# Final attention by query tile in one order over all batches, and the routing's page step and last plan at other units

## What was changed

The final attention becomes one order over the 32 query tiles of all batches. In step n every engine works on the scores of tile n, the turn n + 4 (of the next batch), the exponentials' turn and split of tile n - 1; TensorE weighs tile n - 2, and VectorE writes the result of tile n - 3. `p2T` holds two tiles in place of four. The turned banks are numbered in the order in which they are now used. The gathers of q, k and v wait separately for their buffers, and the values are split behind tile 1 of their batch. In the routing, "start" (the matmul over page counts on TensorE and its copy on VectorE) stands at unit 23 in place of 22 for batches 1 to 6; the last batch's plan has every step but "start" one unit earlier ("start" stays at 14), and its scatters stand at 18, 19 and 24 to 27 in place of 19 to 27.

```diff
--- before.py
+++ after.py
@@ -86,9 +86,9 @@
         self.d = {node: [("node",)], start: [("start",)], pos: [("pos",)]}
 
 
-ROUTES = {"batch": Route(14, 16, 18, 19, 20, 21, 22, 23, 27, {}),
-          "last": Route(7, 9, 10, 11, 12, 13, 14, 16, 18,
-                        {19: (0, 1), 20: (2,), 21: (3,), 22: (4,), 23: (5,), 24: (6, 7), 25: (8, 9), 26: (10,), 27: (11,)}),
+ROUTES = {"batch": Route(14, 16, 18, 19, 20, 21, 23, 23, 27, {}),
+          "last": Route(6, 8, 9, 10, 11, 12, 14, 15, 17,
+                        {18: (0, 1, 2), 19: (3, 4), 24: (5, 6), 25: (7, 8), 26: (9, 10), 27: (11,)}),
           "tail": Route(0, 1, 2, 3, 4, 5, 6, 7, 8, {})}
 LATE_AT = 0
 BIAS_AT = (24, 25, 26, 27)
@@ -1493,7 +1493,7 @@
             qkT = sb3("qkT", [P, 2, 2, 2, KC, N], F32R)
             v2 = sb3("v2", [P, 2, 2, T, D], F32R)
             p2 = sb3("p2", [P, 2, T, N])
-            p2T = sb3("p2T", [P, 2, T, N], F32R)
+            p2T = sb3("p2T", [P, 2, 2, N], F32R)
             res = sb3("res3", [P, 2, T, D])
             nmax, nmaxs = sb3("nmax", [P, 2, T]), sb3("nmaxs", [P, 2, T])
             sums, rs2 = sb3("sums", [P, 2, T]), sb3("rs2", [P, 2, T])
@@ -1508,16 +1508,18 @@
             sum_done, y_full, y_done = sem3("sum_done"), sem3("y3_full"), sem3("y3_done")
 
 
-            UNITS_H = 8
+            LAST, RESULT_LAG = T * B, 3
+
+            H_ORDER = [("turn", n) for n in range(T)]
+            for n in range(LAST + 1):
+                H_ORDER += [("turn", n + T)] if n + T < LAST else []
+                H_ORDER += [("p", n - 1)] if n > 0 else []
+            H_NUMBER = {key: n for n, key in enumerate(H_ORDER)}
 
             def h_number(b, key):
 
                 kind, n = key
-                if b == 0 and kind == "turn":
-                    return n
-                if kind == "turn":
-                    return 4 + UNITS_H * (b - 1) + n
-                return 4 + (UNITS_H * b + 4 if b < B - 1 else UNITS_H * b) + n
+                return H_NUMBER[kind, T * b + n]
 
             def h_slot(b, key):
                 return ps[:, 3 + h_number(b, key) % 3, :]
@@ -1551,10 +1553,13 @@
             @block.gpsimd
             def _(pool):
                 for b in range(B):
-                    if b >= 2:
-                        pool.wait_ge(h_full, h_number(b - 2, ("turn", 3)) + 1)
-                        pool.wait_ge(v_done, b - 1)
                     for r in range(BR):
+                        if b >= 2 and r == 0:
+                            pool.wait_ge(h_full, h_number(b - 2, ("turn", 1)) + 1)
+                        if b >= 2 and r == 1:
+                            pool.wait_ge(h_full, h_number(b - 2, ("turn", 3)) + 1)
+                        if b >= 2 and r == 2:
+                            pool.wait_ge(v_done, b - 1)
                         for t in range(T):
                             n = T * b + t
                             pool.indirect_dma_start(rows[:, b % 2, r, t, :], None, sorted_out,
@@ -1579,21 +1584,29 @@
                     act.activation(p2[:, b % 2, t, :], x_slot(b, t), ACT.Exp, bias=nmaxs[:, b % 2, t:t + 1], scale=SCALE2,
                                    accum_out=sums[:, b % 2, t:t + 1]).then_inc(x_done, 1)
 
-                for n in range(4):
-                    turned(0, n)
-                for b in range(B):
+                def weights(b, t):
+                    if T * b + t >= 2:
+                        act.wait_ge(y_full, T * b + t - 1)
+                    high(b, ("p", t), p2T[:, 0, t % 2, :])
+
+                def values_high(b):
                     act.wait_ge(gathered[2][b % 2], 16 * T * (b // 2 + 1))
                     if b >= 2:
                         act.wait_ge(y_full, T * (b - 1))
                     act.activation(v2[:, b % 2, 0, :, :], rows[:, b % 2, 2, :, :], ACT.Copy).then_inc(v_high, 1)
-                    for t in range(T):
-                        if b + 1 < B:
-                            turned(b + 1, t)
+
+                for n in range(T):
+                    turned(0, n)
+                for n in range(LAST + 1):
+                    b, t = divmod(n, T)
+                    if n + T < LAST:
+                        turned(b + 1, t)
+                    if n > 0:
+                        weights(*divmod(n - 1, T))
+                    if n < LAST:
                         exps(b, t)
-                    for t in range(T):
-                        if b > 0 and t == 0:
-                            act.wait_ge(y_full, T * b)
-                        high(b, ("p", t), p2T[:, 0, t, :])
+                        if t == 1:
+                            values_high(b)
 
 
             @block.vector
@@ -1616,25 +1629,37 @@
                     dve.tensor_scalar(nmaxs[:, b % 2, t:t + 1], nmax[:, b % 2, t:t + 1], SCALE2, None,
                                       ALU.mult).then_inc(x_max, 1)
 
-                for n in range(4):
-                    turned(0, n)
-                for b in range(B):
-                    for t in range(T):
-                        maxima(b, t)
-                        if b + 1 < B:
-                            turned(b + 1, t)
+                def weights(b, t):
+                    low(b, ("p", t), p2T[:, 1, t % 2, :], p2T[:, 0, t % 2, :])
+
+                def values_low(b):
                     dve.wait_ge(v_high, b + 1)
                     low_part(dve, v2[:, b % 2, 1, :, :], rows[:, b % 2, 2, :, :], v2[:, b % 2, 0, :, :]).then_inc(v_done, 1)
-                    dve.wait_ge(x_done, T * (b + 1))
-                    dve.reciprocal(rs2[:, b % 2, :], sums[:, b % 2, :]).then_inc(sum_done, 1)
-                    for t in range(T):
-                        low(b, ("p", t), p2T[:, 1, t, :], p2T[:, 0, t, :])
-                    dve.wait_ge(sum_done, b + 1)
-                    dve.wait_ge(res_loaded[b % 2], 16 * (b // 2 + 1))
-                    for t in range(T):
-                        dve.wait_ge(y_full, T * b + t + 1)
-                        dve.scalar_tensor_tensor(out=res[:, b % 2, t, :], in0=y_slot(b, t), scalar=rs2[:, b % 2, t:t + 1],
-                                                 in1=res[:, b % 2, t, :], op0=ALU.mult, op1=ALU.add).then_inc(y_done, 1)
+
+                def result(b, t):
+                    if t == 0:
+                        dve.wait_ge(x_done, T * (b + 1))
+                        dve.reciprocal(rs2[:, b % 2, :], sums[:, b % 2, :]).then_inc(sum_done, 1)
+                        dve.wait_ge(sum_done, b + 1)
+                        dve.wait_ge(res_loaded[b % 2], 16 * (b // 2 + 1))
+                    dve.wait_ge(y_full, T * b + t + 1)
+                    dve.scalar_tensor_tensor(out=res[:, b % 2, t, :], in0=y_slot(b, t), scalar=rs2[:, b % 2, t:t + 1],
+                                             in1=res[:, b % 2, t, :], op0=ALU.mult, op1=ALU.add).then_inc(y_done, 1)
+
+                for n in range(T):
+                    turned(0, n)
+                for n in range(LAST + RESULT_LAG):
+                    b, t = divmod(n, T)
+                    if n < LAST:
+                        maxima(b, t)
+                    if n + T < LAST:
+                        turned(b + 1, t)
+                    if 0 < n <= LAST:
+                        weights(*divmod(n - 1, T))
+                    if n < LAST and t == 1:
+                        values_low(b)
+                    if n >= RESULT_LAG:
+                        result(*divmod(n - RESULT_LAG, T))
 
 
             @block.tensor
@@ -1672,21 +1697,21 @@
                         pe.wait_ge(y_done, T * b + t - 1)
                     pe.wait_ge(v_done, b + 1)
                     pe.wait_ge(h_done, h_number(b, ("p", t)) + 1)
-                    product(pe, y_slot(b, t), [(both(p2T, t, tiles(j)), both(v2[:, b % 2], j, slice(0, D)))
+                    product(pe, y_slot(b, t), [(both(p2T, t % 2, tiles(j)), both(v2[:, b % 2], j, slice(0, D)))
                                                for j in range(T)]).then_inc(y_full, 1)
 
-                for n in range(4):
+                for n in range(T):
                     turn(0, n)
-                for b in range(B):
-                    for t in range(T):
+                for n in range(LAST + 2):
+                    b, t = divmod(n, T)
+                    if n < LAST:
                         scores(b, t)
-                        if b + 1 < B:
-                            turn(b + 1, t)
-                    turn_p(b, 0)
-                    for t in range(T):
-                        if t + 1 < T:
-                            turn_p(b, t + 1)
-                        weigh(b, t)
+                    if n + T < LAST:
+                        turn(b + 1, t)
+                    if 0 < n <= LAST:
+                        turn_p(*divmod(n - 1, T))
+                    if n >= 2:
+                        weigh(*divmod(n - 2, T))
 
 
 def constants():
```

## The computation

```python
def _fff(x, node_w, node_b, w1, b1, w2, b2):
    for _ in range(DEPTH):                      # 4 decisions, 16 leaves
        score = einsum('nd,nd->n', xf, node_w[cur]) + node_b[cur]
        cur = 2 * cur + 1 + (score >= 0)
    ...                                         # two layers of the token's own leaf

def _L0_ffn_ref(x, ...):                        # x is (8, 512, 256)
    q, k, v = _fff(x, q_...), _fff(x, k_...), _fff(x, v_...)
    attn = softmax(einsum('bqd,bkd->bqk', q, k) * 256 ** -0.5, axis=-1)
    return einsum('bqk,bkd->bqd', attn, v)

x = x + _L0_xattn_ref(_layernorm(x), ctx_1024, ...)
x = x + _L0_ffn_ref(_layernorm(x), ...)
```

## The kernel as it stood

| | |
|---|---|
| time, median of 3 runs | 1409.95 us (1407.97 to 1410.48) |
| profiled execution: time, span | 1408.57 us, 1406.8 us |
| PE / DVE / ACT / POOL busy over the span | 88% / 62% / 50% / 38% |
| first gather of the final attention starts | 1215.6 us |
| 1275 to 1300 us (25 us): PE, DVE, ACT, POOL busy | 20.09, 13.28, 8.63, 14.41 us |
| granted TensorE clock, 1250 to 1375 us, by stretches of 25 us | 0.95, 0.93, 0.93, 0.93, 0.94 |

### Profiler output for the unedited kernel

The page is one execution under the profiler, slowest core; times in us unless marked ns, Lnnn a source line. Parts: engine busy times, 40 slices in busy tenths (PEclk is TensorE's granted clock), DMA queues, the critical chain, the costliest instruction groups (busy, mean ns, idle before and its releaser), DMA issues. The chain is left out here.

```text
span 1406.8 us, 22955 instructions
## 1 busy us (share of the span) xinstructions
PE 1231.4 (88%) x8307; PEld 649.5 (46%) x8307; DVE 872.5 (62%) x1371; ACT 708.5 (50%) x1490; POOL 528.7 (38%) x864
## 2 busy tenths in 40 slices
PE   5799998997999999999989999998878999577777
PEld 4233353353435434433543543353235656366676
DVE  5776675876777676777767777767232333245663
ACT  3066654655555565555556556655603444233442
POOL 3313111351424234242424414333616665565550
PEclk9589999999999999999999999999998999779998
DMA  3872572753255054233505515240309988443440
GB/s 112 104 240 58 113 199 98 136 106 128 37 66 140 1 68 90 84 49 54 140 1 71 110 61 67 37 124 1 136 30 351 275 246 262 145 119 107 135 139 31
DMA packets 125329, 157.17 MB, mean 112 GB/s; under 512 B 13249, under 2 KB 105889, under 8 KB 124705
## 3 DMA queue, kind: packets, MB, share of 16 engines
q1 hardware_dynamic: 115184, 129.47, 38.1%
q0 software_dynamic: 9216, 25.18, 6.4%
q10 hardware_dynamic: 816, 1.05, 0.2%
HBM read 59.31 MB, written 58.33 MB: 84 GB/s over the span
## 5 line engine op out<-in xcount | busy, mean ns | idle before, releaser
L661 ACT ACTIVATE shared<-ps_a 128x512 f32<-128x512 f32 (+1 forms) x1020 | 459.1, 520 | 248.1 <-PE ps_a L1064 242.8
L782 DVE TENSOR_REDUCE rowmax<-ps_d 128x1 f32<-128x640 f32 (+3 forms) x512 | 507.4, 1019 | 115.8 <-PE ps_d L1045 109.6
L1064 PE MATMUL ps_a<-qs,ks 98*128 98x512 bf16 (+1 forms) x1020 | 287.7, 356 | 12.7 <-ACT shared L661 6.1
L1042 PE MATMUL ps_d<-ks,qs 96*128 96x512 bf16 x512 | 208.8, 408 | 47.3 <-DVE rowmax L782 29.9
L1082 PE MATMUL ps_o<-shared,v_sb 128*17 128x512 f32 (+3 forms) x2048 | 235.2, 529 | 6.9 <-ACT pv_sb L717 4.7
L1064 PEld LDWEIGHTS ps_a<-qs,ks 98*128 98x128 bf16 x1020 | 79.0, 99 | 216.2 <-ACT shared L661 130.1
L1044 PE MATMUL ps_d<-ks,qs 96*128 96x128 bf16 (+3 forms) x512 | 161.0, 315 | 0.0
L594 POOL TENSOR_TENSOR carrier_p<-half 128x1 f32<-128x1 f32 x128 | 25.8, 201 | 327.4 <-ACT shared L661 327.4
L1045 PE MATMUL ps_d<-maskb,identb 128*128 128x128 bf16 x512 | 117.2, 229 | 0.0
L1560 POOL DMA_INDIRECT rows<-sorted_out,place x96 | 90.8, 946 | 67.5 <-DVE v L321 33.7
L1420 DVE COPY o_out<-ps 128x512 f32<-128x512 f32 (+1 forms) x71 | 48.8, 688 | 104.6 <-PE ps L1472 97.8
(11 more groups left out here) (172 smaller groups left out, 1645.5 us busy)
## 6 DMA issues: line engine op xcount, KB each, us to landing
ks<-work SPq DMA_DIRECT2D x192, 128.0 KB, 4.6
sorted_in<-zeros SPq DMA_DIRECT2D x8, 2304.0 KB, 11.1
y_in<-sorted_in SPq DMA_DIRECT2D x70, 256.0 KB, 4.2
sorted_out<-o_out SPq DMA_DIRECT2D x70, 256.0 KB, 4.3
qs<-work SPq DMA_DIRECT2D x192, 64.0 KB, 4.4
work<-in_x_dram SPq DMA_DIRECT2D x8, 512.0 KB, 6.1
ctx_in<-in_ctx_dram SPq DMA_DIRECT2D x8, 512.0 KB, 6.5
res<-in_x_dram SPq DMA_DIRECT2D x8, 512.0 KB, 5.5
```

The costliest lines, as they stand in the source:

```text
L661: act.activation(probs[:, u % 3, h, c:N], a_slot(own, ("e", u, h))[:, c:N], ACT.Exp, scale=SCALE1).then_inc(a_done, 1)
L782: dve.tensor_reduce(rowmax[:, h // HG, t, h % HG:h % HG + 1], s[:, 0:N + P * (t + 1)], AX.X, ALU.max, negate=True).then_inc(d_done, 1)
L1042: pe.matmul(s[:, 0:N], q, ks[0:SK, h, 0:N], start=True, stop=True)
L1064: pe.matmul(s[:, c:N], ks[0:SK + 2, HG * g + h, tiles(jt)], qs[0:SK + 2, HG * g + h, c:N], start=True, stop=True).then_inc(a_full, 1)
```

## Timing with the edit

Change in run time: -3.1%.

| | before | after |
|---|---|---|
| time, median | 1409.72 us (1407.97 to 1410.48) | 1366.06 us (1362.39 to 1369.93) |
| span of the profiled execution | 1406.8 us | 1360.4 us |
| first matmul behind the routing (leaf names) starts | 1056.2 us | 1053.8 us |
| from there to the first final gather | 159.4 us | 155.8 us |
| from the first final gather to the end | 191.2 us | 150.8 us |

The ratio is 0.9692, 95% interval 0.9661 to 0.9724: 43.7 us less. The table splits the 46.4 us of the two profiled executions: 40.4 in the final attention, 2.4 up to the end of the routing, 3.6 in the leaf stage between them, whose code is the same.

The account below looks back on a forecast made before the run. The prediction took TensorE's matmuls (14.8 us per batch) as the final attention's bound, with gathers (15.0 us) a close second limit. It summed 1410 - 40 (final attention) - 5 (routing) = 1365 us, range 1352 to 1382 us.

Parts of the forecast that it names:

- 40 us from the final attention: Final attention: other matmuls fill TensorE's waits at changes of phase, forecast to save 40 us.
- 5 us from the routing: Routing: moving the page-count step one unit later was forecast to save 5 us of TensorE's 11.4 us of waits.
- 14.8 us of matmuls at full clock: Final attention: score passes, transposes and value passes take 3.7 us per tile, 14.8 us of the 20.5 us per batch.
- the prediction's list of waits: Final attention: 5.7 us per batch are waits for last turn, values' split and weights' split, and matmuls slowed after those gaps.
- The gathers as a second limit: Final attention: a gather takes 0.946 us and follows after 0.30 us, so twelve need 15.0 us per batch.
- An expectation of 8 us: Follow-up with gathers released together in the new order: TensorE waits for rows, some 8 us over six batches, giving 1374 us.
- the gathers and what follows the last of them: Final attention: gather 92 near 1330 us, then rows, six tiles, tail and store, ending near 1362 in place of 1406.8 us.
- up to a microsecond per batch: Final attention: the value split behind tile 1 makes VectorE wait for ScalarE and may hold TensorE this long.
- One unit more covers them: Routing: one unit's delay covers page-count waits of 11.4 us in seven places, part returning as VectorE's queue; 5 us taken.
- under 1 us: Routing: moved scatters keep GpSimd free for the causal masks, forecast to be worth under 1 us.
- The expectation: Follow-up weighing tile n - 1: the split shows about 1.4 us in each of 32 steps, 45 us in all, 1405 to 1420 us.

## Looking back

### Why the prediction was right, and which term was mis-sized

The prediction was 1365 us, 40 us from the final attention and 5 us from the routing; measured were 1366.06 us, from 1409.72 us before. That the total agrees within 1 us is partly luck, as the terms below show.

**The main cause.** Because all 32 query tiles run as one order in which other matmuls stand between the turn of an operand and its use, TensorE no longer idles while ScalarE and VectorE split it. From the first final gather to the end the trace shows 150.8 us in place of 191.2 us. With the order alone, the routing as before, the kernel took 1366.96 us where the kernel before took 1406.85 us on the same chip (ratio 0.9739, 0.9712 to 0.9767), and this stretch 151.7 us. With TensorE weighing one tile earlier in the same merged loop, so that the product follows right behind the turn, it took 1480 us: the merged loop without the distance is worth nothing. In that run TensorE's wait of 2.5 us per step ended with a result on VectorE that frees the product's bank, but the low part of the weights ended only 0.4 to 0.7 us before it.

**The size of this term.** Predicted were 40 us, and the two profiled executions differ by 40.4 us there. But the old order took 188.4 and 188.6 us in two other traces (the new routing plans alone; the gathers released separately alone), and the new one 151.7 and 152.2 us in two others. So the order is worth 36 to 40 us, and the pair that was compared lies at the upper end.

**The matmuls set the pace.** The prediction put a batch at 14.8 us of matmuls at full clock, against 20.5 us. Measured: 15.5 us. TensorE's idle time fell from 4.2 to 0.3 us per batch. Of the 4.2 us, 2.4 were waits for the weights' low part (14.6 us in six batches), and 1.8 were waits for a result on VectorE that frees a bank (10.8 us in six), which the prediction's list of waits (last turn, values' split, weights' split) didn't name; the new order covers both. The remaining 1.1 us is the clock: the same matmuls took 16.3 us of busy time at a granted clock of 0.94 and 15.2 us at 1.00. "Perfetto Trace Analysis" of the Trainium skill says, in "Optimization Strategy", that a gap which repeats on the engine that should be saturated can point to too few buffers for the next tile; here the two banks that take the value products are enough at a distance of two tiles and not at one, where TensorE waited 2.5 us per step for the result that frees a bank.

**The gathers as a second limit.** Predicted was 15.0 us per batch for twelve gathers, just beside the pace of the matmuls, and that held: they ran at one per 1.27 us, 15.3 us per batch, with hardly a pause to the last. What is above the predicted pace goes with the values' split: in each of four batches one gather, issued while VectorE computed the low part, took 1.34 to 1.53 us in place of 0.95. Over these batches twelve gathers took 15.5 us without a pause (from 1269.8 to 1316.3 us for 36), just as long as TensorE's batch. TensorE's matmuls don't wait for rows in the steady part, and its weight loads only 1.6 us in five batches, but GpSimd has no room either: by this estimate hardly anything of the 0.7 us between 15.5 and 14.8 us could be had on TensorE's side alone. Releasing all gathers of a batch together, in the new order, lengthened the final attention to 155.4 us, 3.2 to 4.6 us more than in the traces with separate waits, with 1368.38 us in all; releasing them separately in the old order changed nothing (ratio 1.0008, 0.9984 to 1.0032). So the separate waits help the new order keep its pace and show no gain of their own. An expectation of 8 us for them was too high.

**The values' split.** The prediction added up the gathers and what follows the last of them, which gave 44.8 us, and took 40, for up to a microsecond per batch in which VectorE waits for ScalarE. Measured are 0.7 us per batch above the matmuls, 0.3 of them idle time. That reaches TensorE through the bank that the late result frees, not through the values themselves, and with the split one tile earlier the batch still took 15.4 us.

**The routing: the mis-sized term.** "One unit more covers them, but part returns as VectorE's queue, so I take 5 us" was the step that missed. The wait of 11.4 us for the page counts did vanish, but 16.4 us of waits for row maxima came in its place (21.3 to 32.5 us in one row, 5.2 in another): the ranking and numbering are work of VectorE, the maxima stand behind them in its queue, and TensorE waits for one or the other. More came back than went, and yet the stage ended a little earlier; what the traces show beside it is the clock (0.97 against 1.00 from 385 to 760 us). In the three traces with the old plans the clock fell to half right behind the wait for a page count near 405 us (0.57 to 0.61 over the 8 us there), and with the new plans it was 1.00 in this place. The length of the wait doesn't explain it: the old one was 1.57 us, and with the new plans a wait of 1.98 us stands at 411 us with the clock at 1.00 behind it. Why the one lowers it and the other doesn't stays open, and so does whether the clock makes the whole of the net gain.

What the plans are worth was measured: with them alone the kernel took 1402.39 us beside 1406.85 us, 4.5 us less by the medians and about 2 us by the ratio (0.9987, 0.9966 to 1.0007). The mark that the scatter of the later stages doesn't touch is the routing's end, which came 1.9 us earlier on average over the five traces with the new plans than over the three without. So 5 us was too much, most likely by about 3 us. Which of the two plans brings the gain was not tried, nor were the moved scatters, put at under 1 us, by themselves.

**What stays unexplained.** 3.6 us of the 46.4 us between the two profiled executions lie in the leaf stage, whose code is the same. Over eight traces it took 155.2 to 159.4 us, with no relation to the edits; so this is scatter, and it hid the miss of the routing term in the total. The order at 36 to 40 us and the plans at about 2 us add up to 38 to 42 us, a little less than the 43.7 us measured.

### What to carry to other kernels

In a stage in which TensorE turns operands that other engines must split, count its matmuls at full clock and compare with the period: the difference is the gain of putting other tiles' matmuls in between, and nearly all of it was had here (20.5 to 15.5 us, 14.8 being the matmuls alone). Choose the distance by the queues and not by the latency of the split: a split of 1.4 us cost 2.5 us of idle time per step when the product followed right behind the turn, because VectorE took another low part before it and the result that frees the product's bank behind it. Moving a small wait of TensorE by a unit brings little (11.4 us of waits went, 16.4 us came, and about 2 us were gained) where the awaited engine has the same work to do before the next thing that TensorE needs; price it by that engine's queue, not by the wait's row.

### What the runs showed of the hardware

Short gaps can cost TensorE twice. In the old order TensorE waited 2.4 us on average for the weights' low part in each batch (14.6 us in six), and the next twelve value matmuls of one batch took 1.66 us and of another 2.90 us, where 1.43 us is the time at full clock (chain of the kernel before):

```profile
1310.34 0.14 issue
1310.47 2.90 PE ps L287 x12
1313.37 0.69 PE ps L1667 x4
1314.06 1.43 PE ps L287 x12
```

The slow ones are at about half speed, the lower of its two levels (1.2 and 2.4 GHz): 2.90 is twice 1.43. The Trainium skill's "TensorE: Matmul & The Clock Gate" says in "Part 1: The HAM clock gate" that the clock gate is set by how busy the array has been recently, with 1.2 GHz when idle and 2.4 GHz when busy; the two durations agree with the two rates, and the slow matmuls stand behind gaps. But the gap alone doesn't decide: the wait of 2.4 us was alike in all six batches, and four of them went on at 1.66 us.

The routing shows the same. In three traces the clock fell to half right behind a gap of 1.57 us, and with the page step one unit later it stayed at 1.00 behind a gap of 1.98 us.

With the product right behind the turn, gaps of 2.5 us on average (4.0 at most) in every step went with a granted clock of 0.80 to 0.86 over stretches of 25 us from 1250 us on. The final attention took 269.0 us in place of 150.8, 3.7 us more for each of 32 steps: 2.5 us of idle time and, as the rest, 1.2 us of slower matmuls. The expectation had counted the idle time alone, at 1.4 us.

A gather of rows held GpSimd for 0.95 us and followed the last after 0.30 us. One that was issued while VectorE computed the low part of the values took 1.34 to 1.53 us (four of four batches from 1255 to 1333 us); that the two share something was not tested.
